# Cross-attention and mixture-of-experts feed-forward: two stages in one block, first bias loaded in the last batch, a signal per normalised slice

## Chip, cores and metric

The kernel runs on one core of one Trainium2 chip. The metric is the device time of one execution in microseconds (us), the median of three runs.

## What is computed

The reference, cut to what matters (16 sequences of 512 queries, 256 wide; 1601 context rows each; 8 experts with 1024 hidden units and 1024 places each):

```python
q = layernorm(x) @ Wq + bq;  K = ctx @ Wk + bk;  V = ctx @ Wv + bv
probs = softmax(where(mask == 0, -inf, q @ K.T / 16))
x = x + layernorm(probs @ V) * gamma + beta
xt = layernorm(x).reshape(8192, 256)
gates = softmax(xt @ wg);  e = argmax(gates)
pos = running count of tokens of expert e;  keep = pos < 1024
h = relu(xt @ w1[e] + b1[e]);  y = (h @ w2[e] + b2[e]) * gate * keep
out = x + y
```

## The kernel before

All matrix products are done with operands split into a high and a low part, three products for one (`three`). The program has two stages, each a function with a block of its own, in which every engine has its own list of instructions. `build` (L1395) allocates what both share (`keep`: the identity, `room`, and the places of the first context buffers, in which the experts' weights are kept later) and calls `attention` and then `experts`.

**Attention** goes over 64 tiles of 128 queries, four to a batch, in steps t from -4 to 68; the engines work on different tiles in one step. In one step TensorE makes the scores of tile t, turns and applies the probabilities of tile t - 1, projects the values of tile t - 2 and the router's logits of tile t - 3. At the end of a batch VectorE works out each token's place in its expert's table (`router`, `places`), and GpSimd scatters finished rows with indirect DMAs into the DRAM table `slots` (L491), four slices a batch; those of the last batch come last of all. SyncE stores the attention output and loads masks and inputs. In step 60 SyncE loads the first expert's w1 into `room` (L397), in step 61 its w2 (L401). ScalarE makes the high parts in step 64 (L581, L584). GpSimd makes both low parts behind its last scatters (L501 to L504), two subtractions over 2048 columns each. SyncE at the end waits for all stores and all scatters (L410 to L412).

Then the block of attention ends (the exit is recorded under L188): all engines meet, GpSimd's queue is drained, and each goes on to its list for the second block.

**Experts** goes over 16 groups of 512 places (two groups to an expert), 8 units of 128 hidden columns to a group, in steps n from -8 on. A unit is six products of 512 columns into `hps` (the hidden product) and, LAG = 2 units later, twelve of 256 columns into `acc`. VectorE adds the bias (b1_t, a column for each unit) to the hidden product (L1295), ScalarE and VectorE split the result (L1247, L1300). The rows of a group are loaded by SyncE from `slots` (`load_rows`), normalised by VectorE in four slices (L1323), turned by TensorE in eight transposes, two halves of four (L1365), and split by ScalarE and VectorE (L1244, L1288). For group 0 this comes in steps -5 to -1, and the first hidden product waits for it, and for the low part of w1. During odd groups ScalarE and GpSimd renew the weights for the next expert, unit by unit (L1253, L1259, L1214, L1219). Results go out by GpSimd's indirect DMAs (L1227).

At the head of the second block SyncE loads, in this order, the rows of group 0, the first bias b1 (64 rows of 128), the second bias b2 for all experts, and then the rows of group 1. TensorE waits for b1, turns it into `xps[0]`, VectorE copies it into b1_t, and only behind that copy does VectorE come to the normalisation of group 0. The weight loads of the next expert wait for the arrival of b1 too (`MET`, L1152). The normalisation of a group signals once, after its fourth slice:

```python
for i in range(ST):
    last = TS(xn[:, i, :], rows[k][:, i, 0:D], rows[k][:, i, D:D + 1],
              rows[k][:, i, D + 1:D + 2], ALU.subtract, ALU.mult)
last.then_inc(S["xn_set"], 1)
```

In the profile's rows the weights carry the names of the places they lie in: w1's parts are ctxT_hi and ctxT_lo, w2's are ctx_hi and ctx_lo, and w1_in and w2_in are room. b_in and b_t are b1_in and b1_t, b_all is b2_all.

Of the kernel before, what the change touches and what calls it, by code (L numbers as in the profile page):

```python
# [19 lines left out]
ALU = mybir.AluOpType  # L20
# [8 lines left out]
P = 128  # L29
# [156 lines left out]
def attention(nc, dram, keep):  # L186

    with ExitStack() as ctx:  # L188
# [1 line left out]
            return ctx.enter_context(nc.sbuf_tensor(name, shape, dt))  # L190

        def sem(name):
            return ctx.enter_context(nc.semaphore(name))


        ident = keep["ident"]
# [123 lines left out]
        w2_v = dram["w2"].rearrange("e (h p) n -> e p h n", p=P)  # L320
        W = keep["weights_sems"]

        block = ctx.enter_context(nc.Block())


        @block.sync
        def _(sp):
# [28 lines left out]
            def step(at):  # L356
# [41 lines left out]
                if t == W1_STEP + 1:  # L398
                    sp.wait_ge(S["turn_full"], TURN_NO[("qk", NB - 1, KT - 1)] + 1)
                    sp.wait_ge(S["kb_sum_set"], QT * NB)  # L400
                    sp.dma_start(w2_in, w2_v[0]).then_inc(W["w2_arrived"], 16)  # L401
                if 0 <= t < 2 * QT:
                    if t == 0:
                        sp.wait_ge(S["blank_set"], 3)
                    sp.dma_start(slots.rearrange("(c p n) w -> c p n w", c=2 * QT, p=P)[t],
                                 blank[:].unsqueeze(1).broadcast_to([P, TOKENS // P // (2 * QT), ROW])) \
                        .then_inc(S["blanks_out"], 16)
# [693 lines left out]
EXPERT_PIPE = Pipeline("experts", -HB, 0, 0, 0, UNITS + LAG + 1)  # L1101


WEIGHTS_SEMS = "w1_arrived w2_arrived w1_hi_set w1_lo_set w2_hi_set w2_lo_set".split()


def weight_places(keep):
# [8 lines left out]
def experts(nc, dram, keep):  # L1116

    with ExitStack() as ctx:  # L1118
# [1 line left out]
            return ctx.enter_context(nc.sbuf_tensor(name, shape, dt))  # L1120

        def sem(name):
            return ctx.enter_context(nc.semaphore(name))

        ident = keep["ident"]
        w1_in, w2_in, w1_hi, w1_lo, w2_hi, w2_lo = weight_places(keep)
        b1_in = sb("b1_in", [EXPERTS * HB, P])
        b1_t = sb("b1_t", [P, EXPERTS * HB])
        b2_all = sb("b2_all", [P, EXPERTS, D])
        rows = [sb(f"rows{n}", [P, ST, ROW]) for n in range(2)]  # L1130
        token_of = [sb(f"token_of{n}", [P, ST], U32) for n in range(2)]
# [12 lines left out]
        acc = [ctx.enter_context(nc.psum_tensor(f"acc{n}", [P, SG], F32)) for n in range(ST)]  # L1144

        S = {}
        for name in ("b1_in b2_in b1_full b1_set rows_in0 rows_in1 xn_set token_of_set "
                     "x_turned x_hi x_lo hid_full hid_set hid_hi_set hid_lo_set "
                     "hid_used acc_full base_set result_set out0 out1").split():
            S[name] = sem("e_" + name)  # L1150
        S.update(keep["weights_sems"])
        MET = (S["b1_in"], 16)  # L1152
        rows_in = [S["rows_in0"], S["rows_in1"]]
        out_done = [S["out0"], S["out1"]]
        slots_v = dram["slots"].rearrange("(g p n) w -> g p n w", g=EXPERTS * GROUPS, p=P)
# [7 lines left out]

        refreshed = lambda n: (n // PER + 1) * HB + n % HB + 1

        block = ctx.enter_context(nc.Block())

        @block.sync
        def _(sp):
            def load(at, dst, src, arrived, split, e_of):  # L1170

                blocks_split, = at.ahead(sp, lambda n: HB * e_of(n))
                sp.wait_ge(*MET)
                sp.wait_ge(split, blocks_split)
                sp.dma_start(dst, src[at.value(e_of)]).then_inc(arrived, 16)

            def load_rows(at, g_of):
                g = g_of(at.t)
                if g >= 2:
                    base_set, = at.ahead(sp, lambda n: ST * (g_of(n) - 1))  # L1180
                    sp.wait_ge(*MET)
                    sp.wait_ge(S["base_set"], base_set)
                sp.dma_start(rows[g % 2][:], slots_v[at.value(g_of)]).then_inc(rows_in[g % 2], 16)

            def step(at):
                n = at.t
                g, hb = n // HB, n % HB
                if n == -HB:
                    load_rows(at, lambda n: 0)
                    sp.dma_start(b1_in[:], dram["b1"].rearrange("e (h p) -> (e h) p", p=P)).then_inc(S["b1_in"], 16)  # L1190
                    sp.dma_start(b2_all[:], dram["b2"].partition_broadcast(P)).then_inc(S["b2_in"], 16)
                new_expert = n >= 0 and n // PER + 1 < EXPERTS
                if new_expert and n % PER == 0:
                    load(at, w1_in, w1_v, S["w1_arrived"], S["w1_lo_set"], lambda n: n // PER + 1)
                if new_expert and n % PER == LAG:
                    load(at, w2_in, w2_v, S["w2_arrived"], S["w2_lo_set"], lambda n: n // PER + 1)
                if hb == 6 and group_ok(g + 2):
                    load_rows(at, lambda n: n // HB + 2)

            EXPERT_PIPE.run(sp, step)  # L1200
            for n in range(2):
                sp.wait_ge(out_done[n], 16 * ST * EXPERTS * GROUPS // 2)
# [61 lines left out]
        def _(dve):  # L1264
            v = nc.vector
            TT, TS, STT = v.tensor_tensor, v.tensor_scalar, v.scalar_tensor_tensor
            dve.wait_ge(S["b1_full"], 1)
            v.tensor_copy(b1_t[:], xps[0][:, 0:EXPERTS * HB]).then_inc(S["b1_set"], 1)
            dve.wait_ge(S["b1_set"], 1)

            def step(at):
# [45 lines left out]
                if group_ok(grp + 1) and hb == HB - KT - 3:  # L1317
                    k = (grp + 1) % 2
                    dve.wait_ge(rows_in[k], at.count(lambda n: 16 * ((n // HB + 1) // 2 + 1)))
                    if grp >= 0:  # L1320
                        dve.wait_ge(S["x_turned"], at.count(lambda n: KT * (n // HB + 1)))
                    for i in range(ST):
                        last = TS(xn[:, i, :], rows[k][:, i, 0:D], rows[k][:, i, D:D + 1],  # L1323
                                  rows[k][:, i, D + 1:D + 2], ALU.subtract, ALU.mult)
                    last.then_inc(S["xn_set"], 1)

            EXPERT_PIPE.run(dve, step)

# [1 line left out]
        def _(pe):  # L1330
            mm = nc.tensor.matmul

            def three(out, w_hi, w_lo, m_hi, m_lo, first, last):
# [1 line left out]
                mm(out, w_hi, m_lo, start=False, stop=False)  # L1335
                return mm(out, w_lo, m_hi, start=False, stop=last)  # L1336

            pe.wait_ge(S["b1_in"], 16)
            nc.tensor.transpose(xps[0][:, 0:EXPERTS * HB], b1_in[:], ident[0:EXPERTS * HB, 0:EXPERTS * HB]) \
                .then_inc(S["b1_full"], 1)  # L1340
            pe.wait_ge(S["b1_set"], 1)

            def step(at):
# [14 lines left out]
                if group_ok(grp + 1) and HB - KT - 1 <= hb < HB - 1:  # L1358
                    k = hb - (HB - KT - 1)
                    if k == 0:  # L1360
                        pe.wait_ge(S["xn_set"], at.count(lambda n: n // HB + 2))
                        if grp >= 0:
                            pe.wait_ge(S["x_lo"], at.count(lambda n: KT * (n // HB + 1)))
                    for i in range(ST):
                        last = nc.tensor.transpose(xps[k][:, i * P:i * P + P], xn[:, i, k * P:k * P + P], ident[:])  # L1365
                    last.then_inc(S["x_turned"], 1)
                u = n - LAG
# [27 lines left out]
def build(nc, x, ctx_in, ctxT_in, mask, wq, bq, wk, bk, wv, bv, gamma, beta, wg, w1, b1, w2, b2, out):  # L1395
    dram = dict(x=x, ctx=ctx_in, ctxT=ctxT_in, mask=mask, wq=wq, bq=bq, wk=wk, bk=bk, wv=wv, bv=bv, gamma=gamma, beta=beta,
                wg=wg, w1=w1, b1=b1, w2=w2, b2=b2, out=out,
                slots=nc.dram_tensor("slots", [TOKENS, ROW], F32, kind="Internal").ap())
    with ExitStack() as ctx:
        keep = {name: ctx.enter_context(nc.sbuf_tensor(name, shape, dt)) for name, shape, dt in (  # L1400
            ("ident", [P, P], F32), ("room", [P, JT + QT, D], F32),
            ("ctx_hi0", [P, JT, D], F32R), ("ctxT_hi0", [P, KT, SKP], F32R))}
        keep["ctx_lo0"] = twin(nc, ctx, "ctx_lo0", [P, JT, D])
        keep["ctxT_lo0"] = twin(nc, ctx, "ctxT_lo0", [P, KT, SKP])
        keep["weights_sems"] = {name: ctx.enter_context(nc.semaphore(name)) for name in WEIGHTS_SEMS}
        attention(nc, dram, keep)
        experts(nc, dram, keep)

# [25 lines left out]
```

## Time and profile before

| | us |
|---|---|
| median of 3 runs | 1339.36 |
| lowest and highest | 1337.63, 1340.53 |
| the profiled execution | 1342.46 |
| its span, first to last instruction | 1340.6 |
| TensorE busy in the span | 1249.4 |
| VectorE, ScalarE, GpSimd busy | 981.1, 756.3, 563.8 |
| mean granted TensorE clock | 0.978 |

All rows of the trace are of that one profiled execution, and their times count from the start of its span. PE is TensorE (PEld its weight loads), DVE VectorE, ACT ScalarE, POOL GpSimd, SP SyncE; a q behind a name means the engine's sequencer, which handles waits, drains and the issue of DMAs. The granted clock is a share of 2.4 GHz: 1.00 is that level, 0.50 is 1.2 GHz. Every row names the line of the kernel, the operation, and the tiles written and read.

### The profile page before, as it was taken

What the parts mean: (1) busy time and instruction counts of PE and PEld (TensorE: products, weight loads), DVE (VectorE), ACT (ScalarE), POOL (GpSimd) and SP (SyncE); (2) the same over time, 40 slices, a digit from 0 to 9 for tenths busy, and PEclk for the clock granted to TensorE, in tenths of its full rate; (3) what the DMA queues carried; (4) which work ended last, traced back from release to release, by engine and by line L of the source; (5) the groups of instructions that cost most, each with busy time, mean ns of one, the idle gap of its engine ahead of it and who ended that gap; (6) DMA issues with size and microseconds to landing.
All of it is one profiled execution on the core that took longest, in us unless ns stands there. A gap on an engine that the chain in (4) does not pass through costs nothing. (4 is left out here: it accounts for less than half of the span.)

```text
span 1340.6 us, 23704 instructions
## 1 busy us (share of the span) xinstructions
PE 1249.4 (93%) x8625; PEld 1160.1 (87%) x8625; DVE 981.1 (73%) x2360; ACT 756.3 (56%) x1415; POOL 563.8 (42%) x548
## 2 busy tenths in 40 slices
PE   6899999999999999999999999993599999999997
PEld 5899899898998998989989899992499999899996
DVE  4667787877878777787777888763377777777774
ACT  5676666767667676666767667652143343344331
POOL 3333345443444434444454444525043463254342
PEclk8999999999999999999999999996699999999999
DMA  6867535436345363452634525330312321331200
GB/s 221 263 209 226 198 117 176 167 126 202 125 165 181 111 217 134 141 196 97 218 140 131 201 85 200 110 106 20 127 54 97 114 85 59 105 111 52 100 29 13
DMA packets 96964, 181.93 MB, mean 136 GB/s; under 512 B 8880, under 2 KB 76822, under 8 KB 96720
## 3 DMA queue, kind: packets, MB, share of 16 engines
q1 hardware_dynamic: 90704, 166.31, 36.8%
q0 software_dynamic: 6144, 14.09, 2.8%
q8 instruction: 70, 1.15, 0.3%
q14 instruction: 46, 0.38, 0.1%
HBM read 149.38 MB, written 33.82 MB: 137 GB/s over the span
## 5 line engine op out<-in xcount | busy, mean ns | idle before, releaser
L925 PE MATMUL outp<-ctx_hi,probsT_hi 128*128 128x256 f32 (+1 forms) x832 | 244.8, 294 | 0.0
L927 PE MATMUL outp<-ctx_hi,probsT_lo 128*128 128x256 f32 (+1 forms) x832 | 233.4, 281 | 0.0
L926 PE MATMUL outp<-ctx_lo,probsT_hi 128*128 128x256 f32 (+1 forms) x832 | 232.9, 280 | 0.0
L1247 ACT ACTIVATE hid_hi<-hid 128x512 fp32r<-128x512 f32 x128 | 80.9, 632 | 239.5 <-DVE hid L1295 239.5
L925 PE MATMUL scores<-ctxT_hi,qkT_hi 128*128 128x402 f32 x512 | 200.1, 391 | 4.8 <-DVE qkT_lo L653 2.8
L651 DVE TENSOR_TENSOR probsT_lo<-turn,probsT_hi 128x512 fp32r<-128x512 f32 (+1 forms) x256 | 149.9, 586 | 57.2 <-ACT probsT_hi L514 55.3
L926 PE MATMUL scores<-ctxT_lo,qkT_hi 128*128 128x402 f32 x512 | 178.5, 349 | 0.0
L927 PE MATMUL scores<-ctxT_hi,qkT_lo 128*128 128x402 f32 x512 | 178.4, 348 | 0.0
L514 ACT ACTIVATE probsT_hi<-turn 128x512 fp32r<-128x512 f32 (+1 forms) x256 | 131.5, 514 | 74.6 <-PE turn L979 65.7
L925 PEld LDWEIGHTS outp<-ctx_hi,probsT_hi 128*128 128x128 f32 (+1 forms) x832 | 156.7, 188 | 2.9
L454 POOL TENSOR_TENSOR row<-ve,halves 128x1 f32<-128x1 f32 x64 | 35.9, 562 | 292.4 <-DVE ve L751 292.3
L1295 DVE TENSOR_SCALAR hid<-hps,b_t 128x512 f32<-128x512 f32 x128 | 95.7, 748 | 85.1 <-PE hps L1336 85.1
L926 PEld LDWEIGHTS outp<-ctx_lo,probsT_hi 128*128 128x128 f32 (+1 forms) x832 | 156.8, 188 | 0.7
L927 PEld LDWEIGHTS outp<-ctx_hi,probsT_lo 128*128 128x128 f32 (+1 forms) x832 | 156.2, 188 | 0.0
L597 ACT ACTIVATE probs<-probs,negmax 128x1608 f32<-128x1608 f32 x64 | 105.0, 1640 | 85.8 <-DVE negmax L775 85.7
L1334 PE MATMUL acc<-ctx_hi,hid_hi 128*128 128x256 f32 x512 | 146.9, 287 | 1.4 <-DVE hid_lo L1300 1.4
L1335 PE MATMUL acc<-ctx_lo,hid_hi 128*128 128x256 f32 x512 | 144.0, 281 | 0.0
L1336 PE MATMUL acc<-ctx_hi,hid_lo 128*128 128x256 f32 x512 | 143.5, 280 | 0.0
L979 PE MATMUL turn<-ident,probs 128*128 128x128 f32 (+1 forms) x832 | 134.0, 274 | 6.0 <-DVE attnT_lo L651 3.7
L545 ACT ACTIVATE mask_neg<-mask_in,masked 128x804 bf16<-128x804 uint32 (+1 forms) x128 | 122.3, 956 | 0.0
L765 DVE CUSTOM_DVE_ANT_0 probs<-scores,mask_neg 128x1608 f32<-128x1608 f32 x64 | 116.7, 1823 | 4.3 <-PE scores L927 4.3
L442 POOL TENSOR_TENSOR ctx_lo<-ctx_lo_raw,ctx_hi 128x768 fp32r<-128x768 f32 (+2 forms) x48 | 116.1, 2420 | 2.9 <-ACT ctx_hi L528 2.4
(160 smaller groups left out, 3240.0 us busy)
## 6 DMA issues: line engine op xcount, KB each, us to landing
mask_in<-in_mask_BxSxS_ik SPq DMA_DIRECT2D x64, 800.5 KB, 4.4
ctxT_lo_raw<-in_ctx_1024T SPq DMA_DIRECT2D x32, 804.0 KB, 7.3
room<-in_L_ffn_w SPq DMA_DIRECT2D x16, 1024.0 KB, 5.7
ctx_lo_raw<-in_ctx SPq DMA_DIRECT2D x16, 640.0 KB, 7.3
slots<-blank SPq DMA_DIRECT2D x8, 1040.0 KB, 10.2
rows<-slots SPq DMA_DIRECT2D x16, 520.0 KB, 3.4
room<-in_x SPq DMA_DIRECT2D x16, 512.0 KB, 9.3
ctx_lo_raw<-in_ctx SPq DMA_DIRECT2D x16, 512.0 KB
```

The lines of the kernel that those rows point to most:

```text
L442: last = g.tensor_tensor(out=ctx_lo[par][:, j0:full, :], in0=ctx_raw[par][:, j0:full, :], in1=ctx_hi[par][:, j0:full, :].bitcast(F32), op= ...
L514: a.activation(out, in_, kw.pop("func", ACT.Copy), **kw).then_inc(S["turn_evac"], 1)
L545: made = a.activation(mask_neg[:, k0:k1], mask_in[:, k0:k1].bitcast(U32), ACT.Relu, bias=masked[:], scale=-MASKED)
L651: ins = TT(out=out, in0=psum, in1=hi.bitcast(F32), op=ALU.subtract)
L765: v.tensor_tensor_reduce(out=probs[:].rearrange("p (c w) -> p c w", c=NC), in0=scores[:, :, 0:CW], in1=mask_neg[:].rearrange("p (c w) -> p ...
L925: mm(out, w_hi, m_hi, start=first, stop=False)
L926: mm(out, w_hi, m_lo, start=False, stop=False)
L927: return mm(out, w_lo, m_hi, start=False, stop=last)
L979: last = nc.tensor.transpose(bank[0:n, o:o + P], probs[:, j * P:j * P + n], ident[:])
L1334: mm(out, w_hi, m_hi, start=first, stop=False)
L1335: mm(out, w_hi, m_lo, start=False, stop=False)
L1336: return mm(out, w_lo, m_hi, start=False, stop=last)
```

## The change

The two stages use one block, which `build` opens; the exit between them, with its meeting of all engines, is gone. Each engine goes from its attention list to its experts list on its own. Since the semaphores of both stages now live side by side, they are held in a scope around both. b1 is loaded by SyncE in step 61 of attention, behind w2, into a part of `room` that no weights use, and b1_t lies beside it. The rows of group 1 are loaded right behind those of group 0, ahead of b2. Each slice of the normalisation signals, and each of TensorE's first four transposes waits for its own slice.

```diff
@@ attention @@
         def sem(name):
-            return ctx.enter_context(nc.semaphore(name))
+            return keep["held"].enter_context(nc.semaphore(name))
...
-        block = ctx.enter_context(nc.Block())
+        block = keep["block"]
...
                     sp.dma_start(w2_in, w2_v[0]).then_inc(W["w2_arrived"], 16)
+                    sp.dma_start(bias_places(keep)[0], dram["b1"].rearrange("e (h p) -> (e h) p", p=P)) \
+                        .then_inc(W["b1_arrived"], 16)
...
+def bias_places(keep):
+
+    spare = keep["room"][:, JT + QT - 1, :]
+    return spare[0:EXPERTS * HB, 0:P], spare[:, P:P + EXPERTS * HB]
@@ experts @@
-        b1_in = sb("b1_in", [EXPERTS * HB, P])
-        b1_t = sb("b1_t", [P, EXPERTS * HB])
+        b1_in, b1_t = bias_places(keep)
...
-        MET = (S["b1_in"], 16)
+        MET = (S["b1_arrived"], 16)
...
-        block = ctx.enter_context(nc.Block())
+        block = keep["block"]
...
                 if n == -HB:
                     load_rows(at, lambda n: 0)
-                    sp.dma_start(b1_in[:], dram["b1"].rearrange("e (h p) -> (e h) p", p=P)).then_inc(S["b1_in"], 16)
+                    load_rows(at, lambda n: 1)
                     sp.dma_start(b2_all[:], dram["b2"].partition_broadcast(P)).then_inc(S["b2_in"], 16)
...
-                if hb == 6 and group_ok(g + 2):
+                if hb == 6 and 0 <= g and group_ok(g + 2):
                     load_rows(at, lambda n: n // HB + 2)
...
                     for i in range(ST):
-                        last = TS(xn[:, i, :], rows[k][:, i, 0:D], rows[k][:, i, D:D + 1],
-                                  rows[k][:, i, D + 1:D + 2], ALU.subtract, ALU.mult)
-                    last.then_inc(S["xn_set"], 1)
+                        TS(xn[:, i, :], rows[k][:, i, 0:D], rows[k][:, i, D:D + 1],
+                           rows[k][:, i, D + 1:D + 2], ALU.subtract, ALU.mult).then_inc(S["xn_set"], 1)
...
-            pe.wait_ge(S["b1_in"], 16)
-            nc.tensor.transpose(xps[0][:, 0:EXPERTS * HB], b1_in[:], ident[0:EXPERTS * HB, 0:EXPERTS * HB]) \
+            pe.wait_ge(S["b1_arrived"], 16)
+            nc.tensor.transpose(xps[0][:, 0:EXPERTS * HB], b1_in, ident[0:EXPERTS * HB, 0:EXPERTS * HB]) \
                 .then_inc(S["b1_full"], 1)
...
                     if k == 0:
-                        pe.wait_ge(S["xn_set"], at.count(lambda n: n // HB + 2))
                         if grp >= 0:
                             pe.wait_ge(S["x_lo"], at.count(lambda n: KT * (n // HB + 1)))
                     for i in range(ST):
+                        if k == 0:
+                            pe.wait_ge(S["xn_set"], at.count(lambda n: ST * (n // HB + 1) + i + 1))
                         last = nc.tensor.transpose(xps[k][:, i * P:i * P + P], xn[:, i, k * P:k * P + P], ident[:])
@@ build @@
-    with ExitStack() as ctx:
+    with ExitStack() as held, ExitStack() as ctx:
...
+        keep["held"] = held
+        keep["block"] = ctx.enter_context(nc.Block())
         attention(nc, dram, keep)
         experts(nc, dram, keep)
```

## Rows read from the trace of the kernel before

**Rows 1.** The page: busy us of each engine, share of the span, instructions.

```profile
PE 1249.4 (93%) x8625; PEld 1160.1 (87%) x8625; DVE 981.1 (73%) x2360; ACT 756.3 (56%) x1415; POOL 563.8 (42%) x548
```

**Rows 2.** Busy time by stretches: us, each engine, granted clock, DMA share, GB/s.

```profile
925.00:930.00 5.00, 0.00 (x0) 0.00 (x0) 0.49 (x4) 0.00 (x0) 2.83 (x3) 0.50 0.04 11
970.00:1340.60 370.60, 361.14 (x2355) 326.66 (x2353) 270.46 (x490) 129.52 (x265) 156.32 (x176) 0.99 0.21 74
```

**Rows 3.** Instructions of the block's exit: ns min/median/max, first and last start.

```profile
L188 POOLq DRAIN  x1: 17555/17555/17555, 928.1 to 928.1; - x1
L188 SPq COMPARE_BRANCH  x1: 38/38/38, 932.7 to 932.7; - x1
L188 SPq DRAIN  x1: 7/7/7, 932.9 to 932.9; - x1
L188 SPq EVENT_SEMAPHORE  x1: 17/17/17, 945.8 to 945.8; - x1
```

**Rows 4.** The chain of waits around the restart: start us, us, what.

```profile
945.89 0.33 SPq L1183
946.27 3.06 DMA b_in<-in_L_ffn_b
949.77 0.24 DVE b_t L1268
950.03 1.39 DVE xn L1323 x4
951.56 1.95 PE xps L1365 x8
953.54 0.61 ACT xT_hi L1244
954.91 0.79 PE hps L1334
956.13 0.43 PE hps L1336
961.42 0.24 PE hps L1334
```

**Rows 5.** DMA issues at 945.5 to 946.25: KB each, us to landing.

```profile
rows<-slots SPq DMA_DIRECT2D x1, 520.0 KB, 3.3
```

**Rows 6.** GpSimd's timeline, 930 to 941: start us, us, engine, line, operation.

```profile
930.38 0.98 POOL L491 DMA_INDIRECT slots<-row,slot  x1 [0.30 <-issue]
931.37 4.52 POOL L502 TENSOR_TENSOR ctxT_lo<-room,ctxT_hi 128x2048 fp32r<-128x2048 f32 x1
935.82 4.51 POOL L504 TENSOR_TENSOR ctx_lo<-room,ctx_hi 128x2048 fp32r<-128x2048 f32 x1
```

**Rows 7.** TensorE's waits, 960 to 1330: us in total, times, longest.

```profile
PE acc L1334 <- DVE hid_lo L1300: 1.4, 3, 0.7
```

**Rows 8.** SyncE's timeline in the last batch.

```profile
872.90 0.38 SPq L401 DMA_DIRECT2D room<-in_L_ffn_w  x1
881.22 0.34 SPq L363 DMA_DIRECT2D out<-row  x1
```

**Rows 9.** VectorE beside GpSimd, timelines at 27, 950 and 990 us.

```profile
24.06 5.62 POOL L442 TENSOR_TENSOR ctx_lo<-ctx_lo_raw,ctx_hi 128x768 fp32r<-128x768 f32 x2 [2.37 <-ACT ctx_hi L528]
27.68 2.03 DVE L758 TENSOR_SCALAR kb<-kb_sum,bqk 128x4 f32<-128x4 f32 x1
...
950.03 0.41 DVE L1323 TENSOR_SCALAR xn<-rows 128x256 f32<-128x256 f32 x1
...
990.23 0.97 POOL L1227 DMA_INDIRECT out<-result,token_of  x1 [0.30 <-issue]
990.60 0.87 DVE L1323 TENSOR_SCALAR xn<-rows 128x256 f32<-128x256 f32 x1
```

**Rows 10.** TensorE's timeline at an earlier restart.

```profile
35.94 0.70 PE L925 MATMUL scores<-ctxT_hi,qkT_hi 128*128 128x402 f32 x1 [2.04 <-DVE rowmax L765]
...
39.31 0.39 PE L926 MATMUL scores<-ctxT_lo,qkT_hi 128*128 128x402 f32 x1
```

More of the change, by code:

```diff
@@ L1101 @@
 EXPERT_PIPE = Pipeline("experts", -HB, 0, 0, 0, UNITS + LAG + 1)
-WEIGHTS_SEMS = "w1_arrived w2_arrived w1_hi_set w1_lo_set w2_hi_set w2_lo_set".split()
+WEIGHTS_SEMS = "w1_arrived w2_arrived w1_hi_set w1_lo_set w2_hi_set w2_lo_set b1_arrived".split()
+def bias_places(keep):
+    spare = keep["room"][:, JT + QT - 1, :]
+    return spare[0:EXPERTS * HB, 0:P], spare[:, P:P + EXPERTS * HB]
 def weight_places(keep):
@@ L1122, in sem @@
         def sem(name):
-            return ctx.enter_context(nc.semaphore(name))
+            return keep["held"].enter_context(nc.semaphore(name))
         ident = keep["ident"]
         w1_in, w2_in, w1_hi, w1_lo, w2_hi, w2_lo = weight_places(keep)
-        b1_in = sb("b1_in", [EXPERTS * HB, P])
-        b1_t = sb("b1_t", [P, EXPERTS * HB])
+        b1_in, b1_t = bias_places(keep)
         b2_all = sb("b2_all", [P, EXPERTS, D])
@@ L1146, in experts @@
         S = {}
-        for name in ("b1_in b2_in b1_full b1_set rows_in0 rows_in1 xn_set token_of_set "
+        for name in ("b2_in b1_full b1_set rows_in0 rows_in1 xn_set token_of_set "
                      "x_turned x_hi x_lo hid_full hid_set hid_hi_set hid_lo_set "
@@ L1267, in _ @@
             dve.wait_ge(S["b1_full"], 1)
-            v.tensor_copy(b1_t[:], xps[0][:, 0:EXPERTS * HB]).then_inc(S["b1_set"], 1)
+            v.tensor_copy(b1_t, xps[0][:, 0:EXPERTS * HB]).then_inc(S["b1_set"], 1)
             dve.wait_ge(S["b1_set"], 1)
```

## The prediction

> **What bounds the kernel now.** I read the page's engine shares first. TensorE is busy 93% of the span [rows 1], so what can be gained is in its holes. The busy time by stretches finds the hole: in 925 to 930 us TensorE does nothing at all, and from 970 to the end it is busy 361 of 371 us [rows 2]. Between the last product of the attention stage and the first hidden product of the experts lies the change of stage.
>
> What ends it is read from two views. The instructions of the block's exit show who met whom: SyncE had finished its own waits and taken its branch at 932.7, but its meeting semaphore came at 945.8, and the only long drain is GpSimd's, from 928.1 over 17.6 us, so to 945.65 [rows 3]. All others waited for GpSimd. Then the chain of waits shows the restart: SyncE issues the rows of group 0 at 945.89 and the first bias at 946.27; the bias lands at 949.33, TensorE turns it, VectorE copies it at 949.77, normalises four slices from 950.03, TensorE turns them in eight operations from 951.56 to 953.51, ScalarE and VectorE split them, and the first hidden product starts at 954.91 [rows 4]. The rows themselves took 3.3 us from issue to landing [rows 5], thus were there at 949.2, just ahead of the bias.
>
> What GpSimd did all that time stands in its own timeline: the last scatter of rows at 930.38, then the two big subtractions for the low parts of the weights, 931.37 for 4.52 us and 935.82 for 4.51 us, to 940.33 [rows 6]. The experts need the first of them only at the first hidden product, and the second two products later.
>
> Past the restart TensorE is the bound: from 960 to 1330 it waited for VectorE's hid_lo 1.4 us in all [rows 7]. So a shift of the first hidden product moves the end by as much.
>
> **The change part by part.** *The meeting goes.* SyncE still waits for its stores and scatters, which the branch at 932.7 closes; the next instruction behind the branch stood 0.2 us later (the drain at 932.9, in the same view). So the rows are issued at 932.9 and land at 936.2. *The first bias goes.* It is asked for one whole batch earlier. TensorE turns it and VectorE copies it right after the router's last operation, near 926; both engines then have nothing until 936, so this costs nothing, and a gap of ten us is the cover. Its issue on SyncE comes behind the last weight load at 872.90, and SyncE's next issue is at 881.22, after a wait for VectorE [rows 8]: half a microsecond there is covered too.
>
> *The rows meet GpSimd.* This is where I do not take the plain shift. The rows land at 936.2, inside GpSimd's second subtraction (935.82 to 940.33). Two places show what such a normalisation does beside GpSimd. A VectorE operation of the same kind, a scalar operation from SBUF to SBUF with a per-partition scalar, starts at 27.68 on only 4 columns and takes 2.03 us, to 29.71; GpSimd's subtractions ran until 29.68 [rows 9]. And the normalisation's own line: 0.41 us normally, but 0.87 us for the fourth slice at 990.60, while a GpSimd indirect DMA ran to 991.20; it ended 0.27 us after that [rows 9]. The same stands in all seven groups with a weight refresh. So I take it as held until 940.33.
>
> The sum, held: the first slice ends at 940.33 + 0.27 = 940.60, three more at 0.33 ((1.39 - 0.41) / 3, the four slices at 950.03 taking 1.39 together and the first of them 0.41 [rows 4, 9]) make 941.58. *One signal per slice:* TensorE's first three turns run under the slices; five of eight are left after the last one, 0.13 + 5 x 0.244 = 1.35, to 942.93, where all eight would have made 943.66, a gain of 0.73. ScalarE, VectorE and the gaps from the last turn to the product were 1.40 (953.51 to 954.91), so the product starts at 944.33. That is 954.91 - 944.33 = 10.58 us.
>
> *TensorE's clock.* In rows it is at the lower level (granted 0.50, 1.2 GHz) all through the hole [rows 2]. After 954.91 the products follow each other every 0.43 us until 961.0, then every 0.24, the higher level (2.4 GHz) [rows 4]; that is 6.1 us at half speed, 3.05 lost. The restart at 35.94 took until about 39.3, where a product of 402 columns drops below 0.4 us: 3.4 us, 1.7 lost [rows 10]. Both ends are kept, and between them I take the middle, 2.4 lost, a gain of 0.6 (0 to 1.35). Total 11.2 us.
>
> *The rest, at nothing.* Per-slice signals in the other fifteen groups: TensorE never waited for these slices there [rows 7], the covering work being hidden products. If that cover were gone, they could only start earlier. The rows of group 1 now go ahead of the second bias: that bias is first read in the fifth unit, four units of 6 x 0.43 = 2.6 us after the start, beyond 954, against an issue near 934. The weight loads of expert 1, which hung on the bias's semaphore, now wait for the two subtractions alone and come earlier; they are behind the rows on SyncE's queue, and nobody reads them for eight units. The first hidden product wants the first subtraction (935.89): done. The first outgoing product wants the second (940.33), three units after 944.3: done.
>
> *The supply of instructions* behind the branch is not shown apart. Below, nothing: the issue at 945.89 followed the meeting's semaphore at 945.8 at once. Above, one transfer like the bias's, 3.06 us [rows 4]. Rows at 939.3 would still be there before 940.33, so I take zero; it would bite only if the hold did not exist.
>
> The profiled execution took 1342.46 us for a span of 1340.6, so 1.9 lies around it, which the change does not touch; it is 3.1 above the median of the runs, and I subtract from the median: 1339.36 - 11.2 = 1328.2.
>
> **The rivals.** *Free port.* The normalisation streams beside GpSimd. For it: 256 elements at 0.33 us a slice is no faster than a single stream. Against it: [rows 9]. Then the slices run from 936.24 to 937.63, the product starts 0.13 + 1.22 + 1.40 later at 940.38, and the gain is 14.53 + 0.6 = 15.1: 1324.2 us. The same comes out if the rows land 0.4 us sooner and VectorE slips in between the two subtractions. The Trainium skill, in "SBUF — State Buffer", section "SBUF: two separate sides", gives an exclusive lock only to a VectorE operation in a two-port mode or with two SBUF inputs; by the rate in the trace this one would be neither, and by that rule the time would be the free one. The held rows speak against it. 0.17.
>
> *GpSimd is longer than it looks.* Its drain ended 5.3 us after its last shown work (945.65 against 940.33). If that is work which holds the port, the first slice starts at 945.65, the product at 949.65, and the gain is 5.3 + 0.6: 1333.5 us. Against it: at 29.71 VectorE came free right at the shown end. 0.05.
>
> *The change doesn't do what it says.* If some meeting stays between the two bodies, only the bias's turn and copy (949.19 to 950.03, 0.8) and the slices' 0.7 are saved: 1337.9, which is no change. 0.03.
>
> *Slower: the clock stays low.* The restart is TensorE's first load after 20 us of little; if it is then left at the lower level, each 2 us cost 1. The gain is 10.58 + 3.05 less half of that stretch, zero at 27 us and slower by 2.7 us from 33 us on; at 60 us the time would be 1355.7. Against it: both restarts shown rose within 6.1 us [rows 4, 10]. 0.02.
>
> **Numbers.** The held case has 0.73. Its own bounds: the clock (0 to 1.35), a microsecond for unseen gaps, and the spread of the runs (1337.63 to 1340.53), so 1326.0 to 1331.5. The free case at 1324.2 has to be taken in to leave out no more than 2 in 10: 1323.2 to 1331.5. A measurement can tell about 0.2%, 2.7 us, from no change. Faster by more: held, free and long GpSimd, 0.95. Within: 0.03. Slower: 0.02.
>
> **What the profile after would show.** No drain between the stages; rows issued at about 932.9 after the same scatter; b_t copied near 926; the first normalised slice ending just after the second subtraction (a long first slice of some 4 us is the held case, four of 0.41 from 936.2 the free one); transposes that start before the last slice ends; hidden product 10 to 11 us earlier; the same distance from it to the end, but for the clock. The forecast is wrong if the product starts before 941 or after 946, if the subtractions themselves grow, or if the stretch from product to end changes by over 2 us.

## The result, and the profile after

The changed kernel took 1328.99 us (median of 6 runs, 1326.39 to 1331.78), the kernel before 1339.99 in the 6 runs beside them (1337.63 to 1344.06). The ratio is 0.9916, with a 95% interval of 0.9898 to 0.9934: 11.0 us less (8.8 to 13.7 by the interval), where 11.2 was forecast, and 1328.99 lies inside the forecast's 1323.2 to 1331.5.

The profiled execution took 1326.39 us for a span of 1324.6. Nothing of the block's exit [rows 3] is left in its trace. The chain of waits, from the last scatter to the first hidden products, answers to [rows 4]; columns are start us, us, what:

```profile
926.12 2.21 DMA slots<-row,slot
...
928.35 0.03 SPq L414
...
928.59 3.16 DMA rows<-slots
...
931.85 4.39 DVE xn L1330
...
936.37 2.22 PE xps L1372 x8
...
938.62 0.61 ACT xT_hi L1251
...
939.25 0.70 DVE xT_lo L1295
...
939.99 0.80 PE hps L1340
```

There is no meeting and no bias in it any more. SyncE waits for the last scatter (L414) and issues the rows at once. Then one normalised slice takes 4.39 us. GpSimd's timeline says why, and VectorE's shows where the bias went (start us, us, engine, line, operation). First GpSimd:

```profile
927.10 4.52 POOL L504 TENSOR_TENSOR ctxT_lo<-room,ctxT_hi 128x2048 fp32r<-128x2048 f32 x1
931.55 4.51 POOL L506 TENSOR_TENSOR ctx_lo<-room,ctx_hi 128x2048 fp32r<-128x2048 f32 x1
```

and VectorE:

```profile
921.18 0.18 DVE L870 RECIPROCAL row<-gsum 128x4 f32<-128x4 f32 x1
921.27 0.19 DVE L1275 COPY room<-xps 128x64 f32<-128x64 f32 x1
931.85 5.34 DVE L1330 TENSOR_SCALAR xn<-rows 128x256 f32<-128x256 f32 x4 [10.38 <-DMA rows<-slots]
```

The first slice started at 931.85, 0.30 behind the start of GpSimd's second subtraction, and ended at 936.23, 0.17 behind its end at 936.06. The bias was copied at 921.27, right behind the router's last operation. That is ten us ahead of the normalisation, which it used to hold up, and 21 us ahead of its own first use, the bias added to the first hidden product at 942.96.

The stage before this one ended 4.3 us earlier in the profile after, so times can't be compared as they stand. I therefore measure **the hole**: from the start of GpSimd's last scatter to the start of the first hidden product. It was 954.91 - 930.38 = 24.53 us before [rows 4, 6] and is 939.99 - 926.12 = 13.87 now: 10.66 less, where the prediction had 10.58. The clock came back 4.86 us behind the product (944.85) instead of 6.12.

**The 4.3 us are not the change's.** They arise in the first 36 us. TensorE's timeline of the kernel before:

```profile
13.13 1.71 PE L947 MATMUL small<-bq,mask_in 128*128 128x1 f32 x8
...
15.55 2.05 PE L951 MATMUL small<-mask_in,value 128*128 128x256 f32 x4
```

and of the changed kernel:

```profile
13.09 0.95 PE L949 MATMUL small<-bq,mask_in 128*128 128x1 f32 x8
...
14.35 1.11 PE L953 MATMUL small<-mask_in,value 128*128 128x256 f32 x4
```

The same products take nearly half the time, and the first softmax exponential starts at 32.03 instead of 36.24. Nothing there was edited. What differs is TensorE's pace and, where the trace shows it, its clock. The granted clock in 27 to 30 us (stretch, its length, each engine's busy us, granted clock, DMA share, GB/s), before:

```profile
27.00:30.00 3.00, 3.00 (x10) 2.97 (x9) 2.71 (x4) 3.00 (x6) 2.69 (x1) 0.50 0.00 0
```

and after:

```profile
27.00:30.00 3.00, 2.69 (x15) 2.35 (x13) 0.17 (x1) 0.57 (x2) 0.00 (x0) 1.00 0.83 281
```

At 13 us the same view prints 1.00 for both, so there the level is read from the pace alone: 2.05 against 1.11 us is the ratio of the hidden products at the two levels, 0.43 against 0.23. All fourteen profiled executions of this study sort by these two signs. Where the four products at L953 took 1.11 us, the exponential stood at 31.9 to 32.6 us; where they took 2.05, it stood at 33.3 to 34.1 with a granted clock of 1.00 in 27 to 30, and at 36.2 and 36.3 with 0.50. Both late ones are there: the kernel before, and e3, a variant of the changed kernel. e5 had 2.05 us and 34.07 in one execution, 1.11 and 31.93 in the other. So it is a draw of each execution and not tied to the edit. The kernel before was profiled once, and that profile had the late draw. Why the clock rises early or late is not shown.

So the 16.0 us between the two profiled spans are 4.3 from the first stage, 10.7 of hole, 0.6 of clock (half of 6.12, less half of 4.86), and 1.3 for a slow group that only the execution of before had (below), less some 0.8 behind the clock's return. Of the last, 0.34 lie at the very end: from the start of the last group's first hidden product to the end of the span it was 34.75 us before and 35.09 after, though the last outgoing DMA starts 28.26 us behind that product in both. The kernels with two blocks (e1, e8) have 34.74 and 34.69 there, the others with one block 35.03 to 35.09, and e11 35.29. So a kernel with one block ends some 0.3 us later behind its last DMA, which the prediction did not have. Most of the rest lies ahead of the first `acc`: the third unit's last hidden product started at 946.26 and the next product only at 946.80, behind `hid_lo`, where before they followed each other within 0.23 us. I did not test either by itself.

### The profile page after: what moved, and what is told of

Its sections match the earlier page's. It is cut to its first block, busy times and chain, and to the rows that moved or that the text cites. A ratio compares the mean times of both kernels' runs of the same rounds, so it can differ in the third digit from the quotient of the medians.

```text
span 1324.6 us, 23693 instructions
## 1 busy us (share of the span) xinstructions
PE 1245.1 (94%) x8625; PEld 1156.1 (87%) x8625; DVE 982.6 (74%) x2360; ACT 755.8 (57%) x1415; POOL 564.8 (43%) x548
## 4 chain that ended last, share of the span: by engine, by line
PE 59%; DVE 26%; ACT 8%; issue 4%; POOL 2%; DMA 1%; SPq 0%; POOLq 0%; DVEq 0%; ACTq 0%
DVE probs L767 6%; PE turn L981 5%; PE hps L1340 4%; PE hps L1341 4%; PE acc L1340 4%; PE hps L1342 4%; PE acc L1341 4%; PE acc L1342 4%; PE scores L927 4%; PE scores L929 4%; PE scores L928 4%; ACT probsT_hi L516 3%; DVE over L857 3%; PE outp L929 3%; PE outp L927 3%
## 5 line engine op out<-in xcount | busy, mean ns | idle before, releaser
L1302 DVE TENSOR_SCALAR hid<-hps,room 128x512 f32<-128x512 f32 x128 | 95.7, 748 | 87.1 <-PE hps L1342 86.8
```

## The experiments

Every kernel below is the changed one with the edit shown, unless another base is named. The time of a run also holds the draw at its start and the slow groups, together several us. So what tells the theories apart is the hole in the profile:

| kernel | hole, us | forecast for it | clock back after, us |
|---|---|---|---|
| before | 24.53 | | 6.12 |
| after | 13.87 | 13.95 | 4.86 |
| e1, meeting kept | 23.05 | 23.0 | 3.12 |
| e2, one signal | 14.57 | 14.6 | 4.82 |
| e3, loads as before | 13.87 | 13.9 | 3.51 |
| e6, longer hold | 15.70 | 16.3 | 3.53 |
| e4, low parts on VectorE | 10.04 | 9.9 | 4.38 |
| e5, the same behind the scatters | 10.25 | 9.9 to 10.3 | 4.43 |
| e7, forms beside GpSimd | 14.68 | | 4.86 |
| e8, meeting kept, low parts on VectorE | 14.08 | 14.0 | 5.60 |
| e9, TensorE kept busy | 10.02 | | 3.05 |
| e10, the changed kernel again | 13.88 | 13.9 | 4.86 |
| e5 again | 10.01 | 10.25 | 5.67 |
| e11, residual rows earlier | 10.02 | | 6.02 |

The clock counts as back with the first hidden product at the faster pace. e1, e2, e3 and e6 ran once each, beside one run of the kernel before at 1342.13 us; e7 and e8 ran once each too.

**e1: the meeting alone put back.** Each stage has a block of its own again; the early bias, the loads and the signals stay.

```diff
-        block = keep["block"]
+        block = ctx.enter_context(nc.Block())
... (in both stages)
```

> The changed kernel with its two blocks, and so the meeting with GpSimd's drain, put back; the early bias, the order of the loads and the signal per slice stay. I read the hole: from the start of GpSimd's last scatter into slots to the start of the first hidden product (24.53 us before the change, 13.87 us after it). Theory (the meeting holds the restart back): the hole is the old one less the bias's turn and copy (0.8) and the slices' overlap (0.7), 23.0 us. Rival (the gain comes from the bias and the slices): the hole stays near 13.9 us.

1334.69 us. Instructions of the block's exit (ns min/median/max, first and last start), to be laid beside [rows 3]:

```profile
L188 POOLq DRAIN  x1: 17555/17555/17555, 924.1 to 924.1; - x1
L188 SPq COMPARE_BRANCH  x1: 38/38/38, 928.7 to 928.7; - x1
...
L188 SPq EVENT_SEMAPHORE  x1: 17/17/17, 941.8 to 941.8; - x1
```

The drain is the same to the nanosecond, and the hole is 23.05. Taken away last, the meeting is 23.05 - 13.87 = 9.2 of the change's 10.7 us; the bias and the signals are the other 1.5 together (0.8 and 0.7 by the prediction).

**e2: one signal for four slices.**

```diff
-                        TS(...).then_inc(S["xn_set"], 1)
+                        last = TS(...)
+                    last.then_inc(S["xn_set"], 1)
... (and TensorE waits once, ahead of its first transpose)
```

> The changed kernel with one signal per normalised group again. Theory (three turns run under the slices): the hole grows from 13.87 to 14.6 us, and TensorE's first turn starts about 0.15 us after the end of the fourth slice. Rival (the four slices were never waited for one by one, and the held port sets it all): 13.9 us. Both expect the distance from the first hidden product to the end to stay at 384.6 us but for the clock's return (up to 1.4 us).

1329.76 us; hole 14.57, so the signals are worth 0.70 us. The prediction had 0.73.

**e3: the loads in their old order and place.** The bias is loaded at the head of the experts' stage again, the rows of group 1 behind b2.

```diff
-                    sp.dma_start(bias_places(keep)[0], dram["b1"]...).then_inc(W["b1_arrived"], 16)
...
-                    load_rows(at, lambda n: 1)
+                    sp.dma_start(b1_in, dram["b1"]...).then_inc(S["b1_arrived"], 16)
```

> The changed kernel with the loads at the head of the experts in the old order: rows of group 0, first bias, second bias, and the rows of group 1 later. Theory (the normalisation is held by GpSimd's second subtraction, and this hides the bias): the bias is copied about 0.6 us after the rows land, still inside the subtraction, and the hole stays at 13.9 us. Rival (nothing hides it): the normalisation begins 0.8 us later and so does the product, 14.7 us.

1332.26 us; hole 13.87, the same as with the early bias. VectorE's timeline shows why:

```profile
937.45 0.22 DVE L1273 COPY room<-xps 128x64 f32<-128x64 f32 x1 [12.06 <-PE xps L1343]
937.72 3.50 DVE L1328 TENSOR_SCALAR xn<-rows 128x256 f32<-128x256 f32 x4
```

GpSimd's second subtraction ran from 935.58 to 940.08 here. The bias's copy at 937.45 held the slices back to 937.72, but that was still inside the subtraction, and they went on only behind it. Once the meeting is gone, the early bias buys nothing beside a held port. Its 0.8 us can be part of the 1.5 of e1, where the meeting stands; with the meeting gone and GpSimd's list short (e5) I did not test it. So the shares depend on the order: with the old loads and one signal, and e2 and e3 taken as adding up, the meeting alone would be 24.53 - 14.57 = 10.0 us, an estimate.

**e6: the hold made longer.** GpSimd does a third subtraction, over 1024 columns that nobody reads, behind the two.

```diff
+            g.tensor_tensor(out=ctx_lo[0][:, HB:JF, :], in0=ctx_hi[0][:, HB:JF, :].bitcast(F32),
+                            in1=ctx_hi[0][:, HB:JF, :].bitcast(F32), op=ALU.subtract)
```

> The changed kernel with a third subtraction of 1024 columns on GpSimd right behind the second; nobody reads what it writes and nobody waits for it. Such an operation took 2.4 us. Theory (VectorE's normalisation can't run beside a GpSimd subtraction): one of the four slices is held for the whole of it and the hole grows by 2.4 to 16.3 us; or, if VectorE passes at the seam between two subtractions with all four slices, the hole stays and the third subtraction shows 1.3 us more. Rival (VectorE waits for the result of the second subtraction or for the rows): the hole stays at 13.9 us and the third subtraction takes 2.4 us.

1331.94 us; hole 15.70. GpSimd's timeline:

```profile
931.53 4.50 POOL L506 TENSOR_TENSOR ctx_lo<-room,ctx_hi 128x2048 fp32r<-128x2048 f32 x1
935.99 1.89 POOL L507 TENSOR_TENSOR ctx_lo<-ctx_hi 128x1024 fp32r<-128x1024 f32 x1
```

and VectorE's first slice:

```profile
931.88 6.16 DVE L1332 TENSOR_SCALAR xn<-rows 128x256 f32<-128x256 f32 x1 [10.42 <-DMA rows<-slots]
```

The slice follows GpSimd: its end at 938.04 is 0.16 behind the third subtraction's end at 937.88. The added hold was 1.83 us, as the hole grew by 1.83 us. The miss of 0.6 against the forecast is the price of the third subtraction, taken as 2.4 and measured at 1.89. This also shows that the slice is held across the seam between two GpSimd operations: it did not get the port at 935.99.

**e4: no subtractions on GpSimd.** VectorE makes both low parts at the end of its attention list.

```diff
@@ GpSimd's list @@
-            g.tensor_tensor(out=w1_lo, in0=w1_in, in1=w1_hi.bitcast(F32), op=ALU.subtract)...
-            g.tensor_tensor(out=w2_lo, in0=w2_in, in1=w2_hi.bitcast(F32), op=ALU.subtract)...
@@ VectorE's list @@
+            dve.wait_ge(W["w1_hi_set"], HB)
+            TT(out=w1_lo, in0=w1_in, in1=w1_hi.bitcast(F32), op=ALU.subtract)...
+            dve.wait_ge(W["w2_hi_set"], HB)
+            TT(out=w2_lo, in0=w2_in, in1=w2_hi.bitcast(F32), op=ALU.subtract)...
```

> The changed kernel with both subtractions of the first expert's weights moved from GpSimd to VectorE, right behind its last router operation and ahead of the bias's copy. VectorE did 1608 columns of such a subtraction in 1.83 us, so two of 2048 take 4.7 us, inside the 10.4 us in which it waits for the rows. Theory (the normalisation was held by GpSimd, and VectorE's two do not delay the scatters): the four slices run 0.41 us each from the landing of the rows and the hole shrinks from 13.87 to 9.9 us, a time near 1325 us. Rival (an operation with two inputs from SBUF now stands in the way of GpSimd's scatters, which begin in that stretch): the last scatter comes up to 4 us later after the router's last operation than its 4.9 us now, and the time is no better than the changed kernel's.

1325.64 us (1324.51 to 1328.80), ratio 0.9904 (0.9887 to 0.9921); the interval overlaps with the changed kernel's, so the hole has to tell. The hold is gone: the hole is 10.04. But the last scatter came 2.05 us later behind the start of the router's last operation (6.99 against 4.94 in the changed kernel), which is the rival of the expectation, by half of what it allowed. GpSimd's timeline:

```profile
923.53 2.10 POOL L493 DMA_INDIRECT slots<-row,slot  x1 [5.68 <-DVE row L866]
925.94 1.90 POOL L493 DMA_INDIRECT slots<-row,slot  x1 [0.30 <-issue]
928.14 0.97 POOL L493 DMA_INDIRECT slots<-row,slot  x1 [0.30 <-issue]
```

and VectorE's:

```profile
922.52 2.28 DVE L892 TENSOR_TENSOR ctxT_lo<-room,ctxT_hi 128x2048 fp32r<-128x2048 f32 x1
924.71 2.28 DVE L894 TENSOR_TENSOR ctx_lo<-room,ctx_hi 128x2048 fp32r<-128x2048 f32 x1
```

The two scatters beside VectorE's subtractions took 2.10 and 1.90 us, the two behind them 0.97. The contention goes both ways, and here it sits on the path.

**e5: the same, behind the scatters.** A small fill on GpSimd behind its last scatter signals, and VectorE waits for it.

```diff
+            g.memset(bias_places(keep)[2], 0.0).then_inc(W["scattered"], 1)
...
+            dve.wait_ge(W["scattered"], 1)
```

> The same, but VectorE begins its two subtractions only when GpSimd has issued its last scatter (GpSimd signals with a fill of 4 columns). Theory: no scatter can be delayed; the subtractions run from about 1.1 us after the last scatter's start for 4.7 us and end about when the rows land, 5.7 us after it; the hole is 9.9 to 10.3 us, a time near 1325 us. Rival (the hold was not GpSimd's subtraction but something else that lasts as long): the first slice is still long, and the hole stays at 13.9 us.

1324.75 us (1321.00 to 1326.10), ratio 0.9892 (0.9873 to 0.9910). VectorE's timeline:

```profile
929.14 2.29 DVE L894 TENSOR_TENSOR ctxT_lo<-room,ctxT_hi 128x2048 fp32r<-128x2048 f32 x1 [5.92 <-POOL room L503]
931.35 2.29 DVE L896 TENSOR_TENSOR ctx_lo<-room,ctx_hi 128x2048 fp32r<-128x2048 f32 x1
933.55 0.22 DVE L1277 COPY room<-xps 128x64 f32<-128x64 f32 x1
934.03 1.38 DVE L1332 TENSOR_SCALAR xn<-rows 128x256 f32<-128x256 f32 x4 [0.26 <-DMA rows<-slots]
```

The scatters kept their pace (last one 4.92 behind the router), the subtractions fill VectorE's idle time while the rows are on their way, and the four slices take 1.38 us. The hole is 10.25: 3.6 us is what the held port cost the changed kernel (3.9 when both ran again, below).

**e7: which forms are held.** Four operations whose results nobody reads run on VectorE from the start of GpSimd's two subtractions: statistics, a scalar operation from PSUM, one from SBUF with per-partition scalars (the normalisation's form), and one from SBUF with constants.

```diff
+            dve.wait_ge(W["p_start"], 1)
+            v.bn_stats(far[:, 0, 0:6], near[:, 0, :])
+            TS(far[:, 0, 8:8 + D], outp[:, 0:D], one, one, ALU.subtract, ALU.mult)
+            TS(far[:, 0, 8 + D:8 + 2 * D - 8], near[:, 1, 0:D - 8], one, one, ALU.subtract, ALU.mult)
+            TS(far[:, 1, 0:D], near[:, 1, 0:D], 1.0, 1.0, ALU.subtract, ALU.mult)
```

> The changed kernel with four more VectorE operations, whose results nobody reads, started when GpSimd begins its first big subtraction: statistics over 256 columns of SBUF; a scalar operation with per-partition scalars from PSUM to SBUF over 256 columns; the same from SBUF to SBUF over 248 columns, the normalisation's form; and one from SBUF to SBUF with two constants over 256 columns. Theory (only some forms are held): the first two take 0.42 us each beside the subtraction, the third is held to the subtraction's end and ends 0.27 us behind it, the fourth is held by the second subtraction or slips in between. Rival (the normalisation's form streams freely, and the first slice was long for another reason): the first three take 0.4 us each and end 1.3 us after the subtraction's start. If the fourth needs 0.13 us less than the third for its columns after a hold, constants run at a doubled rate and per-partition scalars don't.

1326.97 us. VectorE's timeline, with GpSimd's two subtractions at 926.88 to 935.83:

```profile
927.03 0.43 DVE L901 BATCH_NORM_STATS2 ctxT_lo_raw<-ctx_hi 128x6 f32<-128x256 f32 x1 [5.93 <-POOL room L503]
927.38 0.53 DVE L902 TENSOR_SCALAR ctxT_lo_raw<-outp,ident 128x256 f32<-128x256 f32 x1
927.82 8.17 DVE L903 TENSOR_SCALAR ctxT_lo_raw<-ctx_hi,ident 128x248 f32<-128x248 f32 x1
935.91 0.28 DVE L904 TENSOR_SCALAR ctxT_lo_raw<-ctx_hi 128x256 f32<-128x256 f32 x1
```

The second subtraction started at 931.33. The first two forms passed beside them in 0.43 and 0.53 us. The third, the normalisation's, was held for 8.17 us, through both subtractions. I had expected it to end with the first, so that step of my theory was wrong: the hold reaches over the seam, as e6 shows too. The fourth came behind GpSimd, so this run says nothing of whether it is held; what it shows is its pace. It ended 0.20 us behind the third, where a further slice of the normalisation ends 0.33 behind the one ahead of it: the 0.13 us less that the expectation had named.

**e8: meeting kept, GpSimd's list short.** This is e5 with the two blocks of e1.

> The kernel with VectorE's subtractions behind the scatters, with its two blocks and their meeting put back. GpSimd has nothing behind its last scatter but a fill of 4 columns, and the drain. Theory (the drain costs 5.3 us of its own, whatever ran before): the hole from the last scatter's start is 0.98 + 5.3 + 0.2 to the issue of the rows, 3.3 to their landing, and 4.2 to the product, 14.0 us, against 10.25 without the meeting. Rival (the 5.3 us behind GpSimd's shown end were the tail of its subtractions): the meeting ends soon after the last scatter has landed, and the hole is about 10.5 us.

1331.62 us; hole 14.08. Instructions of the block's exit:

```profile
L188 POOLq DRAIN  x1: 8860/8860/8860, 925.0 to 925.0; - x1
...
L188 SPq COMPARE_BRANCH  x1: 38/38/38, 929.8 to 929.8; - x1
...
L188 SPq EVENT_SEMAPHORE  x1: 17/17/17, 934.1 to 934.1; - x1
```

The last work that GpSimd shows here, the small fill, ended at 928.58; its drain ended at 933.86, 5.3 us later. Before it was 945.65 against 940.33, also 5.3. So the tail is the same behind a fill of 0.13 us as behind a subtraction of 4.51; what it consists of is not shown. The cost of the meeting is that tail plus GpSimd's list, and with a short list the meeting still costs 14.08 - 10.25 = 3.8 us.

**e9: TensorE kept busy in the hole.** On e5, 32 products of 512 columns whose results nobody reads stand at the head of TensorE's second list.

```diff
+            pe.wait_ge(S["w1_hi_set"], HB)
+            for i in range(32):
+                mm(hps[i % 2][:], w1_hi[:, 0, 0:P], w1_hi[:, 0, 0:SG], start=True, stop=True)
```

> The kernel with VectorE's subtractions behind the scatters, and 32 more products of 512 columns on TensorE in the hole, on operands that are there, into a bank that the first hidden products overwrite; nobody waits for them. Theory (the restart costs half of the time up to the clock's return, 2.2 us at 4.4 us): the clock is back at the higher level before the turns, which then take 0.12 us apiece instead of 0.24, and the distance from the first hidden product to the end shrinks by 2.2 us; with 0.6 us less on the turns the time falls by 2.8 us against the kernel without them. Rival (the clock falls again in the 2 to 4 us between the last of these products and the turns, or does not come back for them): no difference, and if they run late into the turns, up to 1 us lost.

e8, e9 and the two below, e10 and e5 again, ran beside the same nine runs of the kernel before. e9 took 1324.58 us (1324.09 to 1325.34), ratio 0.9877 (0.9862 to 0.9892). TensorE by stretches (stretch, its length, busy us, granted clock, DMA share, GB/s):

```profile
926.00:928.00 2.00, 2.00 (x9) 0.86 0.09 25
928.00:930.00 2.00, 2.00 (x11) 1.00 0.04 13
930.00:932.00 2.00, 1.25 (x6) 1.00 0.63 183
932.00:934.00 2.00, 0.32 (x2) 0.85 1.02 403
934.00:936.00 2.00, 1.89 (x8) 0.50 1.02 422
...
940.00:942.00 2.00, 2.00 (x10) 0.95 0.99 330
```

The rival occurred. The clock rose under the added products, but it fell again between 932 and 934. The added products had ended at 931.05 and the bias's turn at 931.25, and TensorE had nothing more until the eight turns at 933.68; these ran at the lower level, 2.2 us as without the added products. It came back 3.05 us behind the first product instead of 5.67 in e5 run again. That is worth 1.3 us, half of the difference, with a hole of 10.02; the rest of what the low clock costs stayed. Its range and that of e5 run again overlap.

**e10 and e5 again**, the changed kernel itself and e5 side by side.

> The changed kernel once more, on the same chip and against the same runs of the kernel before, to compare the last variants with it. Expected: 0.992 of the kernel before; hole 13.9 us.

> VectorE's subtractions behind the scatters, once more beside the changed kernel. Expected from the holes (10.25 against 13.87): 3.6 us under the changed kernel, 0.989 of the kernel before.

The changed kernel: 1330.74 us (1329.05 to 1331.54), ratio 0.9920 (0.9907 to 0.9934). e5: 1327.59 (1323.58 to 1328.37), ratio 0.9903 (0.9888 to 0.9918). Their holes were 13.88 and 10.01, 3.9 apart, their medians 3.15; the two intervals overlap, so the step from one to the other rests on the holes. e9's interval and that of the changed kernel do not overlap.

The changed kernel's two profiled executions differ by 5.1 us of span (1324.6 and 1329.7), though their holes are 13.87 and 13.88 and both clocks returned after 4.86. The difference lies in groups of the experts that take 24.6 us instead of 23.3: four of them in this execution, none in the first, 1.28 us each. One looks like this on VectorE:

```profile
980.34 3.56 DVE L1321 SCALAR_TENSOR_TENSOR base<-b_all,rows 128x256 f32<-128x256 f32 x2
```

with GpSimd beside it:

```profile
980.39 0.76 POOL L1221 TENSOR_TENSOR ctxT_lo<-room,ctxT_hi 128x256 fp32r<-128x256 f32 x1
...
982.48 0.74 POOL L1226 TENSOR_TENSOR ctx_lo<-room,ctx_hi 128x256 fp32r<-128x256 f32 x1
```

The first of the two residual rows, an operation with two SBUF inputs, took 3.16 us, from 980.34 to 983.50, which is 0.28 behind the end of GpSimd's four subtractions. In the first execution of the changed kernel the same two rows started at 980.27, GpSimd's subtractions only at 981.21, and the rows took 0.47 and 0.96 us. Over all fourteen profiled executions each of the long groups (24.55 to 25.19 us, 19 in all) goes with one such row of 3.15 us or more, and there is no other row as long. So less than a us in the meeting of two engines decides over 1.28 us for the group.

**e11: that collision moved away.** On e5, the residual rows are made at the first units of a group, where GpSimd does not subtract.

```diff
-                if group_ok(grp) and hb in (4, 5):
+                first = 4 if grp == 0 else 0
+                if group_ok(grp) and hb in (first, first + 1):
... (and the slices counted from `first`)
```

> The kernel with VectorE's subtractions behind the scatters, and in the experts the base rows (VectorE, two inputs from SBUF, four slices a group) in the first two units of a group instead of the fifth and sixth, except in group 0. There GpSimd catches up with four subtractions in a row behind two scatters, and in 0 to 4 groups of a run a base slice takes 3 us and the group 1.28 us more than 23.31. Theory (that slice is held through the row of subtractions, as the normalisation was): no group takes 24.6, and the distance from the clock's return to the end is 379.6 to 380.0 us in the profile, where runs with n such groups have 1.28 n more; the median falls by 1 to 2 us and the runs lie closer. Rival (the slice's hold only moves to the new place, or the long groups come from something else): groups of 24.6 remain, in the same number.

1326.37 us (1326.00 to 1329.51), ratio 0.9901 (0.9882 to 0.9921). The expectation missed. There was no group of 24.6 us and no held row left, but the odd groups now took 23.76 where the even took 23.29, some 3 us over seven of them, and from the clock's return to the end it was 382.3 us where at most 380.0 was expected. The price was spread, not removed. Which wait takes its place I did not settle.

## Why the prediction was right

- **The meeting.** Its cost was read as GpSimd's drain alone. e1 shows that: 9.2 us return with the blocks, by a drain of the same length.
- **The branch and the issue behind it.** From the last scatter to the issue of the rows 2.5 us were forecast, from [rows 3, 6]; 2.47 were measured. Landing took 3.16 instead of 3.3. Nothing was late in the supply of instructions.
- **The held port**, the step on which most hung. 4.38 us for a slice of 0.41, ending with GpSimd, is the held case; the free rival (1324.2) would have shown four slices of 0.41, 1.39 in all. e6 moved the slice's end with GpSimd's by the same 1.83 us, and e5, without GpSimd's work, gave 3.6 us back. A small term was off: the slice ended 0.17 us behind GpSimd, not 0.27.
- **The rule that spoke for the free rival.** e7 and the rows above show an operation with one SBUF tensor as input and no doubled pace held for up to 8.17 us. The Trainium skill, in "SBUF — State Buffer", section "SBUF: two separate sides", ties the exclusive lock to a two-port mode or two SBUF inputs. The prediction took the pace as a sign that this form has neither; the measurement decides against that reading, and the form has to be counted among those that collide. Whether it is in such a mode at its slow pace no run here shows, and that the two engines share a port is what the Trainium skill says there: the runs show which operations wait, and until when. Statistics and a PSUM source went through, in 0.43 and 0.53 us.
- **The signals per slice.** 0.73 forecast, 0.70 shown by e2.
- **The early bias at nothing** on its new place: its copy ended at 921.46, ten us ahead of the normalisation. That its removal from the head gains was true only of the meeting: e3 shows that without the meeting the hold would have covered it. The sum was not touched, since the held case is set by GpSimd's end either way.
- **The clock.** 0.6 forecast, 0.63 measured in the profiled execution. This is the weakest step: the return took from 3.12 to 6.12 us where nothing was done about it, which is up to 1.5 us of time, so the middle of two restarts came out by luck as much as by reading. The clock's other draw, in the first 36 us, is worth up to 4 us of any one execution.
- **The rest of the second stage.** TensorE waited 1.1 us in all for `hid_lo` between 942 and the end, against 1.4 [rows 7]. Product to end was 385.69 before and 384.61 after; less half of the clock's delay and 1.28 for the slow group it is 381.4 and 382.2. The 0.8 us between them, 0.34 of it at the block's end, is a small loss that the prediction put at nothing.
- **GpSimd longer than it looks.** The drain's tail of 5.3 us exists (e8), but it does not hold the port: the slice was free 0.17 us behind GpSimd's last shown work. Of the other rivals, no meeting stayed, and the clock did rise.

In sum 10.58 + 0.6 = 11.2 was forecast, 10.66 + 0.63 = 11.3 measured on these steps and 11.0 between the medians.

## What to carry to other kernels

When a barrier is taken away, look at what the freed work will now run beside: here 3.6 to 3.9 us of the gain were given back to two engines in each other's way, and moving two subtractions to the idle engine, behind the scatters, brought them back. In this kernel a block's exit cost GpSimd's whole list and a tail of 5.3 us, so either have no exit or give GpSimd little ahead of it. And judge a change of a few us by an interval inside the trace that it alone can move, since two executions of one kernel differed by 5 us in places that it doesn't touch.

## What the runs showed of the hardware

- A VectorE operation held by GpSimd stays held over back-to-back GpSimd operations: 6.16 us over two (e6), 8.17 over two (e7), 3.16 for a residual row over four (e10).
- Forms differ. Beside GpSimd's subtractions of 4.5 us, statistics from SBUF took 0.43 us and a scalar operation from PSUM 0.53; the same with an SBUF source and per-partition scalars waited (8.17 us).
- With constants 256 columns took 0.28 us, with per-partition scalars 0.41.
- It goes the other way too: GpSimd's indirect DMA took 2.10 and 1.90 us instead of 0.97 beside VectorE's subtractions of 2048 columns. VectorE does such a subtraction in 2.28 us, GpSimd in 4.51.
- The first 36 us ran at different paces in executions of like kernels, one kernel's own two included, with the first exponential anywhere from 31.9 to 36.3 us; the two at 36.2 and 36.3 had a granted clock of 0.50 in 27 to 30 us, before and e3.
- TensorE's clock came back 3.12 to 6.12 us behind the first product of the second stage. With products kept up until 931.05 it had risen, and it fell again while TensorE had nothing to do (e9).
